# Routing of the last two chunks moved to other steps at the border between attention and experts, the last mix on VectorE, and the slot table in another PSUM bank

## The chip, the cores and the metric

One core of a Trainium2 chip runs the whole program. The metric is the device time in microseconds (us) from the start to the end of one execution; the median of three executions of the kernel before is 465.9 us.

## What is computed

N = 3327 rows of 128 numbers go through a graph attention layer and then a mixture-of-experts layer. Cut to what matters:

```
f   = layernorm(x)
Qn  = normalise(f @ Wq.T);  Kn = normalise(f @ Wk.T)
att = softmax(where(adj > 0, Kn @ Qn.T, -9e15))
x   = x + 0.5 * (att @ f) + 0.5 * f          # rows without an edge keep f

g      = layernorm(x)
logits = g @ gate_w + gate_b                 # 16 experts
top 2 of softmax(logits), made to sum to 1
x = x + sum over the two of  p * ((silu(g @ w1[e]) * (g @ w2[e])) @ w3[e])
```

## The kernel before

The rows are padded to 26 tiles of 128. **Attention** runs in G = 13 chunks of 256 rows. In each chunk a loop over 13 steps `u` takes 256 keys at a time: TensorE computes scores (`scores`), ScalarE takes exponentials (`p_hi`, and `bank` in place), VectorE makes the low half (`low_part`, L1036), and TensorE adds the products with the features (`values`). TensorE issues scores three steps ahead (`LEAD`).

**Routing** of a chunk (its "epilogue") is spread over the steps of the following two chunks. Its parts, in their order of need: VectorE's `weights` (softmax denominators), the mix of attention output and features into `x_sb` (`mix_output`, four operations, on GpSimd), VectorE's `stats`, GpSimd's power for the reciprocal deviation (L468), VectorE's `epilogue_norm` (writes `f2`, L1100), TensorE's `transpose_f2` and `gate_logits`, VectorE's `epilogue_route` and `route_end` (top two; `gap_ready`), an exponential (`gate_exp`), `epilogue_one_hot`, TensorE's `ranks`, VectorE's `tails` and `places` (row numbers), and last GpSimd's `scatter_rows`: four indirect DMAs, in two halves, that store the chunk's rows in DRAM sorted by expert. `rows_high` (ScalarE) and `low_rows` (GpSimd) fill the row buffer that they send; `free_rows` on GpSimd waits until a chunk's four stores have landed and then signals that the row buffer may be filled again.

**Experts** work on SLOTS = 67 tiles of 128 sorted rows, each tile of one expert. The first EARLY = 27 tiles hold rows of chunks 0 to 10 alone, so they can start while chunks 11 and 12 are still being routed. Which expert and which rows a tile has stands in a slot table: VectorE computes it in small steps (`count_tiles`, `sum_tiles`, `find_experts`, `find_bases`, `find_rows`, each operation waiting for the one ahead), TensorE turns it into a row (`transpose_slots`), and VectorE copies it (`copy_slots`, signal `sched_done`). The first table is made during the last chunk, the second during the early tiles. After the first, SyncE loads each tile's rows (L314) and TensorE reads the experts' numbers.

A tile passes TensorE (`transpose_rows`, L704), VectorE (`copy_rows`, L1326), TensorE (L756 to L758), ScalarE (silu, L944), VectorE (L1332), TensorE (L769), ScalarE (L947), VectorE (L1336), TensorE (L780 to L782), ScalarE (L951, `y_done`) and GpSimd (`store_rows`, L541: an indirect DMA). There are eight tile buffers: ScalarE may take the row numbers of tile i (L941) once the store of tile i - 8 has landed (`y_stored`). Each engine's queue is strictly in the order written. The routing of the chunks 11 (G - 2) and 12 (G - 1) that is still undone when the attention ends is written between the early tiles by hand, as `if i == ...` lines on each engine.

On TensorE the last scores of the last chunk use PSUM bank 4, in which the first slot table also stood, so these scores come after the table's copy:

```
if last and u == G - 3:
    pe.wait_ge(sched_done, 1)
    scores(c, G - 1)
    early.extend(load_experts(0, FIRST))
```

Of the kernel before, what the change touches and what calls it, by code (L numbers as in the profile page):

```python
# [44 lines left out]
def graph_attention_moe(nc, x, adj, Wq, Wk, gate_w, gate_b, w1, w2, w3, out):  # L45
# [16 lines left out]
    BLOCK = P // (P // E)  # L62
    PARTS = [0, 4, 14, T]
# [10 lines left out]
    with ExitStack() as ctx:  # L74
# [119 lines left out]
        slots_bank = [misc[0][0:1, 0:2 * P], misc[1][0:1, 0:2 * P]]  # L194
# [177 lines left out]
        def _(pool):  # L372
# [98 lines left out]

            def load_weights(kind, e):
# [61 lines left out]
            attention_output(c)  # L534
            free_rows(c)
# [21 lines left out]
            for t in range(EARLY):  # L557
                store_rows(t, t % 8)
                if t == 6:
                    pool.wait_ge(gap_ready, c + 1)  # L560
                    nc.gpsimd.tensor_tensor(small[:, 8, :], euler[:, :], small[:, 7, :], ALU.pow).then_inc(gate_exp, 1)
                if t == 7:
                    low_rows(c)
                if t == 11:
                    scatter_rows(c, 0)
                if t == 12:
                    scatter_rows(c, 1)
                if t == 14:
                    store_padding()
# [4 lines left out]
        def _(pe):  # L574
# [118 lines left out]
            def transpose_slots(k):  # L693

                pe.wait_ge(slots_ready, k)
                for kind in range(2):
                    last = nc.tensor.transpose(slots_bank[k - 1][:, kind * P:(kind + 1) * P], sched[:, 6 + kind:7 + kind], id32[:, :])
# [17 lines left out]
            def chunk(c, last=False):  # L715
                for u in range(G):
                    if u + LEAD < G - (1 if last else 0):
# [73 lines left out]
            for i in range(EARLY):  # L791
# [5 lines left out]
                if i == 2:  # L797
# [20 lines left out]
        def _(act):  # L818
# [134 lines left out]
            for i in range(EARLY):  # L953
# [3 lines left out]
                if i == 7:  # L957
# [12 lines left out]
        def _(dve):  # L970
# [233 lines left out]
            def copy_slots(k, first):  # L1204

                dve.wait_ge(slots_ps, k)
                nc.vector.tensor_copy(slot_table[:, :, first:P],
                                      slots_bank[k - 1].rearrange("p (k t) -> p k t", k=2)[:, :, 0:P - first]).then_inc(sched_done, 1)
# [47 lines left out]

            def epilogue_late(c, u, half):
# [14 lines left out]
            def chunk(c, last=False):  # L1272
                for u in range(G):
# [8 lines left out]
                    else:  # L1282
# [6 lines left out]
                        epilogue_step(c - 1, u, 0)  # L1289
# [4 lines left out]
                        epilogue_step(c - 1, u, 1)  # L1294
                    if last:
                        if u == 5:
                            count_tiles(rest=False)
                            sum_tiles()
# [123 lines left out]
```

## Time and profile before

| what | value |
|---|---|
| median of three executions | 465.9 us (465.68 to 467.57) |
| profiled execution, its time | 466.51 us |
| its span, first to last instruction | 464.8 us |
| TensorE busy, x4868 | 409.1 us, 88% |
| VectorE busy, x1112 | 370.6 us, 80% |
| ScalarE busy, x792 | 316.7 us, 68% |
| GpSimd busy, x350 | 273.3 us, 59% |
| mean granted TensorE clock | 0.968 |

The span and the time of the profiled execution differ by what lies around the first and last instruction. Attention takes most of the span; its last products end near 328.7 us. The first expert tile starts there, and the last tile's store is issued at 445 us, after which the results are read back and added. The border in question reaches from the last chunk (from about 305 us) to the early tiles (to about 380 us).

### The profile page before, as it was taken

To read this page: it belongs to the slowest core of one execution; us is meant where nothing else is said; L and a number is where in the kernel's file an instruction comes from. 1 tells how busy PE (TensorE), PEld (TensorE's weight loads), DVE (VectorE), ACT (ScalarE), POOL (GpSimd) and SP (SyncE) were. 2 spreads that over 40 slices of the span, in tenths; PEclk is the share of its full clock that TensorE was granted. 3 is DMA by queue.
4 is the path that set the end of the run, shared out by engine and by line. 5 is a ranking of instruction groups with operands and counts; after the bars stand their busy time and mean duration, and the time that the engine had idled before them with its cause. 6 is when DMAs were issued, how large, how long until landed. Compare 5 with 4: busy or idle time off the path is not lost.

```text
span 464.8 us, 15077 instructions
## 1 busy us (share of the span) xinstructions
PE 409.1 (88%) x4868; PEld 347.2 (75%) x4868; DVE 370.6 (80%) x1112; ACT 316.7 (68%) x792; POOL 273.3 (59%) x350
## 2 busy tenths in 40 slices
PE   1887899999999999999999999997797969999910
PEld 0555799999999999999999999997454546666600
DVE  5899979798979788888979799978666936777725
ACT  1776767686777778686867777784575648888800
POOL 4545824275757474746657574745467777766720
PEclk9999999999999999999999999999799989999965
DMA  8500479647556575657475664010222243232149
GB/s 240 213 0 3 159 260 327 237 121 246 175 187 200 168 243 165 205 197 215 159 256 169 193 183 177 23 47 24 64 66 82 79 163 99 79 84 86 37 124 316
DMA packets 43960, 70.53 MB, mean 152 GB/s; under 512 B 5066, under 2 KB 27229, under 8 KB 43796
## 3 DMA queue, kind: packets, MB, share of 16 engines
q1 hardware_dynamic: 34740, 54.00, 37.1%
q0 software_dynamic: 5776, 14.38, 8.5%
q10 hardware_dynamic: 3408, 1.70, 1.2%
q8 instruction: 19, 0.31, 0.3%
q14 instruction: 17, 0.14, 0.1%
HBM read 60.29 MB, written 10.82 MB: 153 GB/s over the span
## 4 chain that ended last, share of the span: by engine, by line
PE 53%; DVE 20%; issue 13%; ACT 5%; DMA 4%; POOL 2%; DVEq 1%; SPq 1%; POOLq 0%; ACTq 0%
PE bank L635 5%; PE bank L630 5%; PE bank L631 5%; PE o_ps L664 5%; PE bank L632 5%; PE o_ps L665 5%; PE o_ps L666 5%; DVE p_lo L1036 4%; PE bank L756 3%; PE bank L769 3%; PE bank L757 2%; PE bank L758 2%; DMA qk_hi<-expert_rows 2%; DVE mask L1029 2%; ACT bank L878 2%
## 5 line engine op out<-in xcount | busy, mean ns | idle before, releaser
L877 ACT ACTIVATE p_hi<-bank 128x512 f16<-128x512 f32 x169 | 101.1, 598 | 60.7 <-PE bank L635 59.6
L1036 DVE TENSOR_TENSOR p_lo<-bank,p_hi 128x512 f16<-128x512 f32 x169 | 115.7, 685 | 29.0 <-ACT bank L878 28.0
L664 PE MATMUL o_ps<-f_aug,p_hi 128*128 128x129 f16 x676 | 123.7, 219 | 2.3 <-DVE p_lo L1036 2.3
L665 PE MATMUL o_ps<-f_aug,p_hi 128*128 128x128 f16 x676 | 123.7, 220 | 0.0
L666 PE MATMUL o_ps<-f_aug,p_lo 128*128 128x129 f16 x676 | 123.2, 218 | 0.0
L878 ACT ACTIVATE bank<-bank 128x512 f32<-128x512 f32 x169 | 100.8, 596 | 0.0
L630 PE MATMUL bank<-qk_hi 128*128 (+1 forms) x338 | 91.9, 272 | 2.7 <-DVE mask L1029 2.7
L635 PE MATMUL bank<-id,mask 128*128 128x128 f16 x676 | 92.9, 219 | 0.0
L632 PE MATMUL bank<-qk_hi,qk_lo 128*128 (+1 forms) x338 | 92.1, 272 | 0.0
L631 PE MATMUL bank<-qk_lo,qk_hi 128*128 (+1 forms) x338 | 92.0, 272 | 0.0
L541 POOL DMA_INDIRECT expert_rows<-adj_sb,y_idx x67 | 65.3, 975 | 27.5 <-issue 23.4
L1029 DVE TENSOR_SCALAR mask<-adj_sb 128x512 f16<-128x512 int32 x169 | 78.2, 466 | 3.5 <-DMA adj_sb<-in_adj_dram 3.5
L635 PEld LDWEIGHTS bank<-id,mask 128*128 128x128 f16 x676 | 66.1, 98 | 7.7
L513 POOL DMA_INDIRECT routed_rows<-rows,row_i x52 | 54.1, 1040 | 27.0 <-DVE row_i L1160 16.2
L664 PEld LDWEIGHTS o_ps<-f_aug,p_hi 128*128 128x128 f16 x676 | 65.2, 96 | 3.2 <-DVE p_lo L1036 3.0
L666 PEld LDWEIGHTS o_ps<-f_aug,p_lo 128*128 128x128 f16 x676 | 66.4, 98 | 0.0
L665 PEld LDWEIGHTS o_ps<-f_aug,p_hi 128*128 128x128 f16 x676 | 65.4, 97 | 0.0
L491 POOL TENSOR_TENSOR rows<-f,rows 128x512 f16<-128x512 f32 x13 | 15.0, 1154 | 59.6 <-ACT rows L895 59.6
L1332 DVE TENSOR_TENSOR adj_sb<-adj_sb,bank 128x256 f32<-128x256 f32 x67 | 28.2, 420 | 11.0 <-ACT adj_sb L944 10.3
L944 ACT ACTIVATE adj_sb<-bank 128x256 f32<-128x256 f32 x67 | 25.7, 383 | 16.5 <-PE bank L758 16.3
L630 PEld LDWEIGHTS bank<-qk_hi 128*128 128x128 f16 x338 | 33.8, 100 | 3.5 <-issue 2.4
L632 PEld LDWEIGHTS bank<-qk_hi,qk_lo 128*128 128x128 f16 x338 | 32.9, 97 | 4.0
(190 smaller groups left out, 892.9 us busy)
## 6 DMA issues: line engine op xcount, KB each, us to landing
adj_sb<-in_adj_dram SPq DMA_DIRECT2D x24, 768.0 KB, 4.8
adj_sb<-in_adj_dram SPq DMA_DIRECT2D x12, 1024.0 KB
adj_sb<-in_adj_dram SPq DMA_DIRECT2D x12, 767.0 KB, 5.5
w_raw<-in_L_ffn_w_dram POOLq DMA_DIRECT2D x12, 512.0 KB, 5.9
adj_sb<-routed_rows SPq DMA_DIRECT2D x67, 65.0 KB, 1.9
out_dram<-x_sb SPq DMA_DIRECT2D x5, 320.0 KB, 5.1
qk_hi<-expert_rows SPq DMA_DIRECT2D x4, 320.0 KB, 8.0
qk_lo<-expert_rows ACTq DMA_DIRECT2D x4, 320.0 KB, 8.5
```

The lines of the kernel that those rows point to most:

```text
L541: pool.indirect_dma_start(out=expert_out[:, :], out_offset=bass.IndirectOffsetOnAxis(ap=y_idx[:, b:b + 1], axis=0), in_=y_sb[:, b, :], in_ ...
L630: nc.tensor.matmul(to, q_hi, k_hi, start=True, stop=False)
L631: nc.tensor.matmul(to, q_hi, k_lo, start=False, stop=False)
L632: nc.tensor.matmul(to, q_lo, k_hi, start=False, stop=False)
L635: last = nc.tensor.matmul(s[:, j * CH + a * P:j * CH + (a + 1) * P], mask[:, a, key:key + P], id16[:, :], start=False, stop=(a == 1))
L664: nc.tensor.matmul(o_ps[:, a, 0:D + 1], p_hi[:, b, at], f[:, 0:D + 1], start=first, stop=False)
L665: nc.tensor.matmul(o_ps[:, a, 0:D], p_hi[:, b, at], f[:, LO:LO + D], start=False, stop=False)
L666: last = nc.tensor.matmul(o_ps[:, a, 0:D + 1], p_lo[:, b, at], f[:, 0:D + 1], start=False, stop=final)
L877: nc.scalar.activation(p_hi[:, b, :], bank[b][:, :], ACT.Exp).then_inc(p_hi_done, 1)
L878: nc.scalar.activation(bank[b][:, :], bank[b][:, :], ACT.Exp).then_inc(p_done, 1)
L1029: nc.vector.tensor_scalar(mask[:, :, at], adj_sb[:, :, at], 0.0, MASKED, ALU.is_le, ALU.mult).then_inc(mask0_done if isinstance(c, int) an ...
L1036: nc.vector.tensor_tensor(p_lo[:, b, :], bank[b][:, :], p_hi[:, b, :], ALU.subtract).then_inc(p_lo_done, 1)
```

## The change

On TensorE the scores of the last step move back to their normal place and the slot table goes to the end of the other PSUM bank, `misc[1]`, shortened from 128 to 72 entries (TABLE); its transposes come at step 9 of the last chunk instead of 8, ahead of the logits in the same bank, and VectorE's copy waits for those logits. VectorE does the last chunk's steps in a function of its own, `last_step`, with the statistics and `f2` of chunk 11 ahead of the search of the slot table, and the one-hot of chunk 11 inside the chunk. `take_tiles` moves from the last chunk to early tile 6. The mix of chunk 12 goes from GpSimd to VectorE. GpSimd's `free_rows` stands behind the second early store, and the parts of the routing of chunk 12 stand one to four tiles sooner on every engine.

```diff
@@ GpSimd @@
+            def last_rstd(c):
+                pool.wait_ge(var2_ready, c + 1)
+                nc.gpsimd.tensor_tensor(small[:, 6, :], small[:, 5, :], neg_half[:, 0:2], ALU.pow).then_inc(rstd2_ready, 1)
             c = G - 1
-            attention_output(c)
-            free_rows(c)
+            scatter_rows(c - 1, 0)
+            last_rstd(c)
+            scatter_rows(c - 1, 1)
             for t in range(EARLY):
                 store_rows(t, t % 8)
-                if t == 6:
+                if t == 1:
+                    free_rows(c)
+                if t == 3:
                     pool.wait_ge(gap_ready, c + 1)
                     nc.gpsimd.tensor_tensor(small[:, 8, :], euler[:, :], small[:, 7, :], ALU.pow).then_inc(gate_exp, 1)
+                if t == 4:
+                    low_rows(c)
                 if t == 7:
-                    low_rows(c)
-                if t == 11:
                     scatter_rows(c, 0)
-                if t == 12:
+                if t == 8:
                     scatter_rows(c, 1)
-                if t == 14:
+                if t == 10:
                     store_padding()
@@ TensorE, last chunk and early tiles @@
-                    if u + LEAD < G - (1 if last else 0):
+                    if u + LEAD < G:
                         scores(c, u + LEAD)
+                        if last and u == 9:
+                            pe.wait_ge(f2t_done, c)
+                            transpose_slots(1)
                         if u == 9:
                             gate_logits(c - 1)
-                    if last and u == 8:
-                        transpose_slots(1)
-                    if last and u == G - 3:
+                    if last and u == G - 2:
                         pe.wait_ge(sched_done, 1)
-                        scores(c, G - 1)
                         early.extend(load_experts(0, FIRST))
-                if i == 2:
+                if i == 0:
                     ranks(G - 2)
-                if i == 8:
+                if i == 7:
                     gate_logits(G - 1)
-                if i == 11:
+                if i == 10:
                     ranks(G - 1)
-                if i == 21:
+                if i == 20:
                     transpose_slots(2)
@@ ScalarE, early tiles @@
-                if i == 7:
+                if i == 6:
                     rows_high(G - 1)
@@ VectorE, last chunk @@
+            def last_step(u, half):
+                at = (u, half)
+                if at == (2, 0):
+                    weights_begin(G - 2)
+                if at == (2, 1):
+                    weights_end(G - 2)
+                if at == (5, 0):
+                    stats_begin(G - 2)
+                    stats_end(G - 2)
+                if at == (6, 0):
+                    count_tiles(rest=False)
+                    sum_tiles()
+                if at == (7, 0):
+                    epilogue_norm(G - 2)
+                    find_experts()
+                if at == (8, 0):
+                    find_bases()
+                    find_rows()
+                if at == (11, 0):
+                    dve.wait_ge(logits_ps, G - 1)
+                    copy_slots(1, 0)
+                if at == (12, 0):
+                    epilogue_route(G - 2)
+                    route_end(G - 2)
+                if at == (12, 1):
+                    epilogue_one_hot(G - 2)
...
@@ VectorE, early tiles @@
                 if i == 0:
-                    epilogue_one_hot(G - 2)
                     weights_begin(G - 1)
                     weights_end(G - 1)
-                if i == 1:
                     tails_begin(G - 2)
                     tails_end(G - 2)
-                if i == 2:
+                if i == 1:
                     places_begin(G - 2)
                     places_end(G - 2)
-                if i == 3:
+                    dve.wait_ge(weights_ready, G)
+                    mix_output(G - 1, nc.vector, step)
+                if i == 2:
                     stats_begin(G - 1)
                     stats_end(G - 1)
...
+                if i == 6:
+                    take_tiles()
-                if i == 9:
+                if i == 8:
                     epilogue_route(G - 1)
                     route_end(G - 1)
```

From the one-hot of chunk 12 on, every VectorE part of the early tiles stands one tile sooner (places at 12 instead of 13, the second table's copy at 21 instead of 22).

**GpSimd, from the end of the attention on.** The names are `mix` and `x_sb` for the mix, L513 (before) and L520 (of the change) for the scatters of routed rows, L541 and L549 for the stores of expert tiles. Before:

```order
L355 TENSOR_TENSOR mix<-o_sb,small 128x256
L356 TENSOR_TENSOR keep<-f_sb,small 128x256
L357 TENSOR_TENSOR mix<-mix,keep 128x256
L358 TENSOR_TENSOR x_sb<-x_sb,mix 128x256
L513 DMA routed_rows<-rows,row_i 58752x130 x2
L468 TENSOR_TENSOR small<-small,neg_half 128x2
L513 DMA routed_rows<-rows,row_i 58752x130 x2
L541 DMA expert_rows<-adj_sb,y_idx 6656x128 x7
L561 TENSOR_TENSOR small<-euler,small 128x2
L541 DMA expert_rows<-adj_sb,y_idx 6656x128
L491 TENSOR_TENSOR rows<-f,rows 128x4x128
```

Of the change, the same place and on to the padding stores:

```order
L520 DMA routed_rows<-rows,row_i 58752x130 x2
L477 TENSOR_TENSOR small<-small,neg_half 128x2
L520 DMA routed_rows<-rows,row_i 58752x130 x2
L549 DMA expert_rows<-adj_sb,y_idx 6656x128 x4
L571 TENSOR_TENSOR small<-euler,small 128x2
L549 DMA expert_rows<-adj_sb,y_idx 6656x128
L498 TENSOR_TENSOR rows<-f,rows 128x4x128
...
L549 DMA expert_rows<-adj_sb,y_idx 6656x128 x3
L520 DMA routed_rows<-rows,row_i 58752x130 x2
L549 DMA expert_rows<-adj_sb,y_idx 6656x128
L520 DMA routed_rows<-rows,row_i 58752x130 x2
L549 DMA expert_rows<-adj_sb,y_idx 6656x128 x2
```

The four operations of the mix are gone, the power of the gate (L561, now L571) stands behind four stores instead of seven, and the last scatters and the padding behind them come four stores sooner.

**VectorE in the last chunk.** `p_lo` is the low part of each step; `grid` and `cum_f` are the last two steps of counting tiles, `f` is `f2` of chunk 11. Before:

```order
L1180 TENSOR_REDUCE cum_f<-grid 128x16
L1036 TENSOR_TENSOR p_lo<-bank,p_hi 128x512
L1086 BN_STATS stats<-x_sb 128x6 x2
L1092 BN_AGGR mean_var<-stats 128x2 x2
L1095 TENSOR_SCALAR small<-mean_var 128x2
L1184 TENSOR_SCALAR done_e<-cum_f,part_f 128x16
...
L1202 TENSOR_SCALAR sched<-sched 128x1
L1036 TENSOR_TENSOR p_lo<-bank,p_hi 128x512
L1100 TENSOR_SCALAR f<-x_sb,mean_var,small 128x128 x2
L1036 TENSOR_TENSOR p_lo<-bank,p_hi 128x512 x2
```

Of the change:

```order
L1097 BN_STATS stats<-x_sb 128x6 x2
L1103 BN_AGGR mean_var<-stats 128x2 x2
L1106 TENSOR_SCALAR small<-mean_var 128x2
L1047 TENSOR_TENSOR p_lo<-bank,p_hi 128x512
...
L1191 TENSOR_REDUCE cum_f<-grid 128x16
L1047 TENSOR_TENSOR p_lo<-bank,p_hi 128x512
L1111 TENSOR_SCALAR f<-x_sb,mean_var,small 128x128 x2
L1195 TENSOR_SCALAR done_e<-cum_f,part_f 128x16
```

`f` now stands behind the low part of step 7 instead of step 8, and ahead of the twelve small operations that search the table instead of behind them.

**VectorE at the first early tiles.** `mask<-bank` is `copy_rows`, the first one of tile 0, the second of tile 1. Of the change:

```order
L1353 COPY mask<-bank 128x256
L1159 TENSOR_TENSOR row_of<-misc,next_row 128x32
L1165 TENSOR_TENSOR next_row<-next_row,misc 128x16
L1166 TENSOR_TENSOR row_pick<-one_hot,row_of 128x64
L1169 TENSOR_REDUCE row_f<-row_pick 128x4
L1171 CAST row_i<-row_f 128x4
L357 TENSOR_TENSOR mix<-o_sb,small 128x256
L358 TENSOR_TENSOR keep<-f_sb,small 128x256
L359 TENSOR_TENSOR mix<-mix,keep 128x256
L360 TENSOR_TENSOR x_sb<-x_sb,mix 128x256
L1359 TENSOR_TENSOR adj_sb<-adj_sb,bank 128x256
```

Before, these five operations of the places stood behind the row copy of tile 2, and no mix was on this engine; now they and the mix stand between the row copy of tile 1 and the gating (L1359) of tile 0.

## Rows read from the trace of the kernel before

**Rows 1.** Page: clock in 40 slices of 11.6 us; tile loads with median time to landing.

```profile
PEclk9999999999999999999999999999799989999965
adj_sb<-routed_rows SPq DMA_DIRECT2D x67, 65.0 KB, 1.9
```

**Rows 2.** TensorE, timeline: start, us, line, operation, count [idle before, releaser].

```profile
318.14 0.23 PE L664 MATMUL o_ps<-f_aug,p_hi 128*128 128x129 f16 x1 [0.77 <-DVE p_lo L1036]
320.88 0.44 PE L672 MATMUL misc<-id,f 128*128 128x128 f32 x2 [1.88 <-DVE f L1100]
...
327.87 0.23 PE L664 MATMUL o_ps<-f_aug,p_hi 128*128 128x129 f16 x1 [1.32 <-DVE p_lo L1036]
...
328.56 0.27 PE L704 MATMUL bank<-id,adj_sb 128*128 128x128 f16 x2
```

**Rows 3.** VectorE, timeline, last chunk.

```profile
312.20 0.68 DVE L1036 TENSOR_TENSOR p_lo<-bank,p_hi 128x512 f16<-128x512 f32 x1
...
315.14 0.47 DVE L1086 BATCH_NORM_STATS2 stats<-x_sb 128x6 f32<-128x128 f32 x2
...
319.47 1.35 DVE L1100 TENSOR_SCALAR f<-x_sb,mean_var,small 128x128 f32<-128x128 f32 x2
...
323.14 0.41 DVE L1207 CAST slot_table<-bank 1x256 int32<-1x256 f32 x1 [1.12 <-PE bank L697]
...
327.12 0.69 DVE L1036 TENSOR_TENSOR p_lo<-bank,p_hi 128x512 f16<-128x512 f32 x1 [1.84 <-ACT bank L878]
```

**Rows 4.** SyncE, timeline: the first load of a tile.

```profile
324.57 0.36 SPq L314 DMA_DIRECT2D adj_sb<-routed_rows  x1
```

**Rows 5.** VectorE, timeline, early tiles.

```profile
329.41 0.19 DVE L1127 TENSOR_TENSOR one_hot_sum<-one_hot 128x32 f16<-128x32 f32 x1
...
334.22 0.19 DVE L1148 TENSOR_TENSOR row_of<-misc,next_row 128x32 f32<-128x32 f32 x1 [0.70 <-PE misc L691]
...
335.04 0.17 DVE L1160 CAST row_i<-row_f 128x4 int32<-128x4 f32 x1
...
339.16 0.60 DVE L1100 TENSOR_SCALAR f<-x_sb,mean_var,small 128x128 f32<-128x128 f32 x2 [1.37 <-POOL small L468]
...
346.72 0.16 DVE L1115 TENSOR_TENSOR small<-top_v 128x2 f32<-128x2 f32 x1
```

**Rows 6.** ScalarE, timeline: last attention output, first tile's result, tile 23's row numbers.

```profile
330.42 0.36 ACT L882 COPY o_sb<-o_ps 128x258 f32<-128x258 f32 x1
...
336.77 0.37 ACT L951 ACTIVATE adj_sb<-o_ps,y_gate 128x128 f32<-128x128 f32 x1
...
378.73 0.19 ACT L941 COPY y_idx<-adj_sb 128x1 int32<-128x1 int32 x1 [4.50 <-DMA expert_rows<-adj_sb,y_idx]
```

**Rows 7.** GpSimd, timeline, from the last weights to tile 28's store.

```profile
319.43 2.55 POOL L485 TENSOR_TENSOR w_lo<-w_raw,w_hi 128x256 f16<-128x256 f32 x4
...
336.02 1.07 POOL L513 DMA_INDIRECT routed_rows<-rows,row_i  x1 [1.45 <-DVE row_i L1160]
...
338.38 0.74 POOL L468 TENSOR_TENSOR small<-small,neg_half 128x2 f32<-128x2 f32 x1
...
340.71 0.96 POOL L513 DMA_INDIRECT routed_rows<-rows,row_i  x1 [0.30 <-issue]
344.26 0.99 POOL L541 DMA_INDIRECT expert_rows<-adj_sb,y_idx  x1 [2.59 <-ACT y_gate L942]
...
375.28 0.97 POOL L541 DMA_INDIRECT expert_rows<-adj_sb,y_idx  x1 [0.30 <-issue]
...
390.62 0.97 POOL L541 DMA_INDIRECT expert_rows<-adj_sb,y_idx  x1 [0.33 <-issue]
392.02 0.97 POOL L541 DMA_INDIRECT expert_rows<-adj_sb,y_idx  x1 [0.43 <-issue]
```

**Rows 8.** Windows: stretch, length, each engine's busy us (count), clock, DMA share, GB/s.

```profile
360.00:365.00 5.00, 4.84 (x38) 2.47 (x36) 4.66 (x19) 3.31 (x15) 3.83 (x4) 1.00 0.29 90
400.00:410.00 10.00, 10.00 (x97) 6.87 (x95) 7.49 (x22) 8.78 (x36) 6.80 (x8) 1.00 0.30 82
```

More of the change, by code:

```diff
@@ L62, in graph_attention_moe @@
     BLOCK = P // (P // E)
+    TABLE = SLOTS + -SLOTS % 8
     PARTS = [0, 4, 14, T]
@@ L193, in graph_attention_moe @@
         f2t_bank = misc[1][:, 0:CH]
-        slots_bank = [misc[0][0:1, 0:2 * P], misc[1][0:1, 0:2 * P]]
+        slots_bank = misc[1][0:1, 512 - 2 * TABLE:512]
+        assert CH + P // 2 + 3 * E <= 512 - 2 * TABLE and EARLY + TABLE <= P
         logits_bank, rank_bank = misc[1][:, CH:CH + 2 * E], misc[1][:, CH + P // 2:CH + P // 2 + 3 * E]
@@ L696, in transpose_slots @@
                 for kind in range(2):
-                    last = nc.tensor.transpose(slots_bank[k - 1][:, kind * P:(kind + 1) * P], sched[:, 6 + kind:7 + kind], id32[:, :])
+                    last = nc.tensor.transpose(slots_bank[:, kind * TABLE:(kind + 1) * TABLE], sched[0:TABLE, 6 + kind:7 + kind],
+                                               id32[0:TABLE, 0:TABLE])
                 last.then_inc(slots_ps, 1)
@@ L1206, in copy_slots @@
                 dve.wait_ge(slots_ps, k)
-                nc.vector.tensor_copy(slot_table[:, :, first:P],
-                                      slots_bank[k - 1].rearrange("p (k t) -> p k t", k=2)[:, :, 0:P - first]).then_inc(sched_done, 1)
+                nc.vector.tensor_copy(slot_table[:, :, first:first + TABLE],
+                                      slots_bank.rearrange("p (k t) -> p k t", k=2)).then_inc(sched_done, 1)
             def take_tiles():
@@ L1255, in epilogue_step @@
                     route_end(c)
+            def last_step(u, half):
[24 more added lines that the diff above has]
+                    epilogue_one_hot(G - 2)
+                    assert k[0] == DVE_EP, k[0]
             def epilogue_late(c, u, half):
@@ L1288, in chunk @@
                             epilogue_late(c - 2, u, 0)
-                        epilogue_step(c - 1, u, 0)
+                        last_step(u, 0) if last else epilogue_step(c - 1, u, 0)
                         if not last:
@@ L1293, in chunk @@
                             epilogue_late(c - 2, u, 1)
[L1294 to L1298, printed above, removed]
-                        if u == 6:
-                            find_experts()
-                            find_bases()
-                        if u == 7:
-                            find_rows()
-                        if u == 10:
-                            copy_slots(1, 0)
-                        if u == 11:
-                            take_tiles()
+                        last_step(u, 1) if last else epilogue_step(c - 1, u, 1)
             dve.wait_ge(consts, 1)
```

23 lines of the change are left out of this document (11 added, 12 removed).

## The prediction

> **What bounds the kernel now.** I read the page first, for the clock [rows 1], then the timelines of TensorE, VectorE and GpSimd over the border, and last the chain of waits backwards from the end. From tile 24 or so TensorE sets the pace: over 400 to 410 us it is busy all the time [rows 8], and the stores follow each other every 1.40 us (392.02 - 390.62) with 0.43 us idle on GpSimd [rows 7]. Whatever the border gains there moves the end one for one, since after it nothing is left but 40 odd tiles at that pace.
>
> Ahead of that the pace is GpSimd's. From its first tile store at 344.26 to that of tile 15 at 375.28 [rows 7] its queue never runs empty: 15 stores, the power and the low rows of chunk 12, four scatters and three padding stores in 31.0 us, an issue being 0.97 us and 0.30 of idle. That it decides is shown by tile 23: ScalarE waits 4.50 us for the landing of tile 15's store and goes on at 378.73 [rows 6], 3.45 us after that store was issued. So three things are to be read: when GpSimd starts on tile stores, what delays it from there, and behind which store the scatters and the padding stand. What comes ahead of that start is a chain: end of attention, places of chunk 11, its scatter, its landing.
>
> **The last chunk.** Before, TensorE stands 0.77 us for the low part of step 7, 1.88 us for `f2`, 1.32 us for the low part of step 12 [rows 2]. From step 5 on, VectorE is the late one. Low part 5 ends at 312.9 [rows 3]. Between that and the statistics at 315.14 lie low part 6 (0.7) and the tile counting, so the counting is 2.26 - 0.7 = 1.6 us. In the new order, counted from 312.9: statistics, five small operations, 1.0 (the pitch of small ones is 0.2: five places from 334.22 to 335.21 [rows 5], with a little more for the long ones); low part 6, 0.7; counting, 1.6; low part 7, 0.7: 316.9. TensorE no longer waits for it, as it is free at 318.14 - 0.77 = 317.4. Then `f2`: 0.6 (the pair at 339.16 [rows 5]) to 1.35 (the pair at 319.47 [rows 3], beside GpSimd's subtractions at 319.43 [rows 7]); at its new place GpSimd scatters, so I take 0.6. It is there at 317.5, and the transposes start at 318.1, right behind `values` of step 7, instead of 320.88: 2.8 us earlier. The power that `f2` needs is no obstacle: GpSimd has it ready between its two scatter halves, at about 316.4.
>
> Twelve search operations (2.5) and low parts 8 and 9 (1.4) bring VectorE to 321.2 to 321.4; `values` 9 (0.7), slot transposes and logits (0.8) follow on TensorE to 322.8; copy of the table (0.4), 323.2; low part 12 (0.7), 323.9. Last products from 323.9 instead of 327.87: **the attention ends 4.0 us earlier**. Its scores had been computed long before, and since 0.35 us at most of the 4.0 belongs to the table (323.2 against 323.14 + 0.41), the load of tile 0 hardly moves. Issued at 324.57 [rows 4], landing 1.9 later [rows 1], it was hidden; now it comes at about 326.3 while TensorE is free at 324.6. So a new wait of 1.7 us stands there and tile 0 starts at 326.4 against 328.56: 2.1 earlier.
>
> **From there to the places of chunk 11.** ScalarE's copy of the last output comes 3.3 us behind the start of low part 12 (327.12 to 330.42 [rows 3, 6]); a gate exponential and a table load lie between, unchanged. New: 326.5 to 326.8. The one-hot of chunk 11 ends 2.5 behind low part 12 (329.60, with a row copy in it), new 325.5: ahead of tile 0 on TensorE, so the ranks follow its transposes at once. VectorE then does row copy 0 (0.3), weights (four, 0.8), tails (three, 1.2), row copy 1 (0.2) and places (five, 1.0) from 326.8: 330.2 with gaps, instead of 335.21. **5.0 us earlier.** What went is a row copy, the gating of tile 0, and the wait for ranks of 0.70 [rows 5].
>
> **To the first store.** A scatter starts 0.8 us behind the places (335.21 to 336.02 [rows 5, 7]): 331.0, first half done at 333.4. The mix on VectorE is not in this trace. Lower bound 0.2 us each, the pitch of small operations: 0.8; upper bound 0.69 each, a 128x512 operation for one of 128x256 [rows 3]: 2.8. I take 0.45 each, 1.8, nearer the size's half. Behind it the gating of tile 0 and a row copy (0.7) and statistics (1.0): 333.7. Power, 333.8 to 334.6; second half of the scatter, 0.2 and 2.4: 337.0; first store at 337.3. Before, from the first scatter to the first store took 344.26 - 336.02 = 8.2 us, of which 2.59 are the wait of `free_rows` for the landing [rows 7]; now 6.3. It isn't 2.6 less, since the power waits 0.4 us for the mix. `free_rows` is hidden by two stores (2.5 us against 2.3 of landing); without that cover its rest would come back. The first tile's result was ready at 336.77 [rows 6]; it comes about 1.5 earlier. **The first store is 6.9 us earlier.**
>
> By the Trainium skill ("SBUF — State Buffer", Who interferes with whom) a VectorE instruction with two SBUF inputs contends with a GpSimd one that reads SBUF, one blocking the other for its whole length; the mix has two SBUF inputs and runs beside a scatter. The trace neither shows such a pair nor rules it out; by that rule the sum would be some 2 us worse (rival 1 works that out from rows).
>
> **Behind the first store.** The power of chunk 12's gate now stands behind four stores, at 337.3 + 5.1 = 342.4. VectorE's gap was there 7.6 us after `f2` (339.16 to 346.72 [rows 5]); `f2` comes at 336.7 now (no wait of 1.37), the routing stands one tile sooner (-1.4), `take_tiles` is new in between (six operations, 0 to 1.2): 343.0. Bounds 342.4 (no wait) to 343.8. Price: 0.6. Scatter of chunk 12 at 351: its places, at tile 12 on VectorE, come at 349 to 350, hidden with 1 us to spare. The padding stands ahead of store 11 instead of 15. Store 11 is 31.0 - 4 x 1.27 = 25.9 us behind the first; tile 19 goes on 3.45 later, and tile 23 four tiles of 1.40 (5.6) after that. Before, four stores of 1.27 (5.1) took their place. Price: 0.5.
>
> **The sum:** -6.9 + 0.6 + 0.5 = -5.8 us. The span goes from 464.8 to 459.0, the profiled 466.51 to 460.7. The median before is 0.6 lower than this execution, 465.9, which gives 460.1; I say 460.3. A measurement tells about 0.5%, 2.3 us, from no change.
>
> **Rivals.**
> 1. *The routing of chunk 12 isn't ready when GpSimd gets to it.* Lead over the result, the gap and the places is thin: about 1.5, 0, and 1 us. If each is late by a microsecond, or the mix's upper bound holds (+1.0), the gain is 2.5 to 4.5: about 462.5. A third way to the same time: mix and scatter half (331.0 to 333.4) exclude each other, the statistics come some 2 us later, 462.3. Against that: the pair of `f2` at 339.16 took 0.60 beside a scatter, and only 1.35 beside subtractions [rows 3, 5, 7]. (This is what the rule of the Trainium skill above would make of the mix.)
> 2. *VectorE becomes the bound.* Between 360 and 365 us it is busy 4.66 of 5 [rows 8], and it gets 1.8 of mix and 1.2 of `take_tiles`. If it alone set the pace of the early tiles, only its 2.1 us of earlier start less 3.0 would count, plus the waits it loses (1.37 and 0.70 at least): 1.2 gained, 465, no difference to tell. Against it: with the padding moved, tile 19 has to wait till 367, and VectorE's share up to there is some 4 us short of that.
> 3. *Slower.* GpSimd's queue is in order, so the power that waits for the gap holds every store behind it, and through the eight buffers ScalarE's tile 12 and later. It decides when the gap comes later than 342.4 + 6.9 - 0.5 = 348.8; for 0.5% slower, after 351. `f2` to gap would have to take 14 us instead of 7.6. Result: 468.5. I see nothing that makes it.
> 4. *More:* the wait at the padding leaves TensorE idle for some 4 us in both kernels, and the granted clock averages 0.8 in its slice and 0.7 in the one of the first tiles, a mix of 2.4 and 1.2 GHz, against 0.9 or more elsewhere up to the end of the tiles [rows 1]. 0.2 of a slice of 11.6 us is 2.3 us at most. Should the clock stay up, that is gained on top: 458.
>
> **Chances.** Forecast (456.5 to 462) 0.62, rival 1 0.2, rival 2 0.08, rival 3 0.05, rival 4 0.05. The range 457.8 to 464.2 leaves out the end of rival 2, rival 3 and the far edges. Faster by over 0.5% (under 463.6): 0.87; same 0.08; slower 0.05.
>
> **What would show it.** TensorE's `f2` transposes of chunk 11 directly behind `values` 7; a new idle of 1 to 2 us before its first row transposes, waiting for a load; the mix at 330 to 332 on VectorE; GpSimd's first tile store near 337.3, tile 15's near 369, a power that waits under 1 us; ScalarE's long wait at tile 19 instead of 23, ending near 367; 1.40 us a tile behind it. The prediction is wrong if the first store comes later than 340, if GpSimd stands idle for more than 1 us between it and tile 15's, or if the tiles between 19 and 27 take more than 1.4 us each apart from the low clock.

## The result and the profile after

| | change | before | ratio (95%) |
|---|---|---|---|
| first measurement, medians | 461.23 us (459.34 to 461.97) | 466.74 us (465.68 to 468.19) | 0.985 (0.981 to 0.989) |
| measured again, with rival variants | 460.0 us (459.34 to 461.93) | 468.16 us (465.75 to 470.75) | 0.982 (0.979 to 0.985) |
| profiled execution | 461.97 us, span 460.3 | 466.51 us, span 464.8 | |

The change is 1.5 to 1.8% faster; forecast were 460.3 us and 457.8 to 464.2. The medians are 5.5 us apart in the first measurement and 8.2 in the second. The profiled execution lost 4.5 us, not 5.8. It was the slowest of its measurement both times (461.97 and 461.93 us), so the timelines below show the change at its slow end.

The page of the change: busy time by engine, the granted clock in 40 slices of 11.5 us, and the stores of tiles.

```profile
PE 406.1 (88%) x4868; PEld 347.5 (75%) x4868; DVE 371.7 (81%) x1116; ACT 316.4 (69%) x792; POOL 271.4 (59%) x346
...
PEclk9999999999999999999999999999989989999975
...
L549 POOL DMA_INDIRECT expert_rows<-adj_sb,y_idx x67 | 65.9, 983 | 26.7 <-issue 23.9
```

Four instructions (the mix) went from GpSimd to VectorE; their numbers on the other engines are unchanged. Where the clock row of before had a dip to 7 at the first tiles and one to 8 behind the padding stores [rows 1], there are now two to 8.

TensorE's timeline (start, us, line, operation, [idle before, releaser]) answers to [rows 2]: `f2` of chunk 11, the products of steps 9 and 12, tile 0, the gating of tile 0, and the place where tile 19 is held.

```profile
318.29 0.39 PE L682 MATMUL misc<-id,f 128*128 128x128 f32 x2
...
321.87 0.23 PE L674 MATMUL o_ps<-f_aug,p_hi 128*128 128x129 f16 x1 [0.74 <-DVE p_lo L1047]
...
324.46 0.22 PE L674 MATMUL o_ps<-f_aug,p_hi 128*128 128x129 f16 x1
...
326.58 0.28 PE L715 MATMUL bank<-id,adj_sb 128*128 128x128 f16 x2 [1.28 <-DMA adj_sb<-routed_rows]
...
331.56 0.44 PE L780 MATMUL bank<-id,adj_sb 128*128 128x128 f32 x2 [2.02 <-DVE adj_sb L1359]
...
334.21 0.63 PE L767 MATMUL bank<-w_hi,mask 128*128 x1
...
369.45 0.44 PE L780 MATMUL bank<-id,adj_sb 128*128 128x128 f32 x2 [3.25 <-DVE adj_sb L1359]
...
372.74 0.63 PE L767 MATMUL bank<-w_hi,mask 128*128 x1
...
374.77 0.38 PE L767 MATMUL bank<-w_hi,mask 128*128 x1
```

The wait of 1.88 us for `f2` is gone. A new one of 1.28 us for the load of tile 0 stands in the place that the forecast gave it, and one of 2.02 us that it did not have: the gating of tile 0 is queued behind the mix on VectorE. A little behind each of the two long waits, from about 333.3 to 336.7 us and from 370.8 to 374.2, the same product takes 0.63 us instead of 0.38: TensorE at 1.2 instead of 2.4 GHz.

VectorE, answering to [rows 3, 5]: `f2` in the last chunk, the table's copy, the border.

```profile
317.09 0.79 DVE L1111 TENSOR_SCALAR f<-x_sb,mean_var,small 128x128 f32<-128x128 f32 x2
...
323.29 0.29 DVE L1218 CAST slot_table<-misc 1x144 int32<-1x144 f32 x1 [0.28 <-PE misc L688]
323.51 0.67 DVE L1047 TENSOR_TENSOR p_lo<-bank,p_hi 128x512 f16<-128x512 f32 x1
...
327.79 0.16 DVE L1145 TENSOR_SCALAR small<-small 128x2 f32<-128x2 f32 x1
...
329.27 0.17 DVE L1171 CAST row_i<-row_f 128x4 int32<-128x4 f32 x1
329.35 0.42 DVE L357 TENSOR_TENSOR mix<-o_sb,small 128x256 f32<-128x256 f32 x1
...
330.75 0.43 DVE L360 TENSOR_TENSOR x_sb<-x_sb,mix 128x256 f32<-128x256 f32 x1
331.09 0.41 DVE L1359 TENSOR_TENSOR adj_sb<-adj_sb,bank 128x256 f32<-128x256 f32 x1
...
342.84 0.16 DVE L1126 TENSOR_TENSOR small<-top_v 128x2 f32<-128x2 f32 x1
...
344.32 1.98 DVE L1138 TENSOR_TENSOR one_hot_sum<-one_hot 128x32 f16<-128x32 f32 x1
```

The low part of step 12 starts 3.6 us sooner (327.12 before), the row numbers of chunk 11 are there 5.8 sooner (335.04 before), and the mix is four times 0.42 to 0.45.

ScalarE, answering to [rows 6]: last attention output, results of tiles 0 to 3, row numbers of tile 19.

```profile
326.42 0.36 ACT L893 COPY o_sb<-o_ps 128x258 f32<-128x258 f32 x1
...
334.24 0.37 ACT L962 ACTIVATE adj_sb<-o_ps,y_gate 128x128 f32<-128x128 f32 x1 [0.38 <-PE o_ps L793]
...
336.80 0.37 ACT L962 ACTIVATE adj_sb<-o_ps,y_gate 128x128 f32<-128x128 f32 x1 [0.27 <-PE o_ps L793]
...
368.37 0.19 ACT L952 COPY y_idx<-adj_sb 128x1 int32<-128x1 int32 x1 [4.58 <-DMA expert_rows<-adj_sb,y_idx]
```

GpSimd, answering to [rows 7], from the scatter of chunk 11 to tile 15's store.

```profile
330.26 1.07 POOL L520 DMA_INDIRECT routed_rows<-rows,row_i  x1 [5.79 <-DVE row_i L1171]
...
332.67 0.73 POOL L477 TENSOR_TENSOR small<-small,neg_half 128x2 f32<-128x2 f32 x1
...
334.94 0.96 POOL L520 DMA_INDIRECT routed_rows<-rows,row_i  x1 [0.30 <-ACT y_gate L953]
336.20 1.00 POOL L549 DMA_INDIRECT expert_rows<-adj_sb,y_idx  x1 [0.30 <-issue]
338.02 0.99 POOL L549 DMA_INDIRECT expert_rows<-adj_sb,y_idx  x1 [0.82 <-ACT y_gate L953]
...
340.85 0.97 POOL L549 DMA_INDIRECT expert_rows<-adj_sb,y_idx  x1 [0.55 <-ACT y_gate L953]
343.09 0.72 POOL L571 TENSOR_TENSOR small<-euler,small 128x2 f32<-128x2 f32 x1 [1.26 <-DVE small L1126]
344.00 1.04 POOL L549 DMA_INDIRECT expert_rows<-adj_sb,y_idx  x1 [0.20 <-ACT y_gate L953]
345.07 1.17 POOL L498 TENSOR_TENSOR rows<-f,rows 128x512 f16<-128x512 f32 x1
...
350.24 1.03 POOL L549 DMA_INDIRECT expert_rows<-adj_sb,y_idx  x1 [0.65 <-issue]
...
364.63 0.98 POOL L549 DMA_INDIRECT expert_rows<-adj_sb,y_idx  x1 [0.30 <-issue]
...
369.76 0.98 POOL L549 DMA_INDIRECT expert_rows<-adj_sb,y_idx  x1 [0.30 <-ACT y_gate L953]
```

The first tile store comes at 336.20 instead of 344.26, tile 15's at 369.76 instead of 375.28. So the queue starts 8.1 us sooner and 2.5 of these are gone by tile 15: 0.82, 0.55, 1.26 and 0.65 us of waits stand where it had 0.30 or nothing. The profile puts the first two down to the tiles' results, the third to the gap; for the 0.65, ahead of tile 7's store, it names no other engine. ScalarE's long wait is at tile 19 now, 3.74 us behind the start of store 11 (368.37 - 364.63).

Windows of the change (stretch, length, busy us of PE, PEld, DVE, ACT, POOL with counts, clock, DMA share, GB/s):

```profile
334.00:345.00 11.00, 10.80 (x90) 7.54 (x89) 8.55 (x35) 8.05 (x34) 7.24 (x8) 0.88 0.27 74
...
369.00:380.00 11.00, 10.55 (x83) 7.30 (x83) 6.88 (x22) 7.86 (x35) 8.28 (x9) 0.84 0.32 91
400.00:410.00 10.00, 10.00 (x93) 6.76 (x92) 7.52 (x23) 8.78 (x37) 7.03 (x8) 1.00 0.31 84
```

TensorE is full again from 369 on, but at a clock of 0.84 there.

To compare kernels whose attention took a little more or less, the table counts from ScalarE's copy of chunk 11's output at the start of the last chunk (305.48 us before, 305.88 in the change). "Last" is tile 66's store.

| us from that copy | tile 0 | row numbers | first store | gap of chunk 12 | store 15 | last | end |
|---|---|---|---|---|---|---|---|
| before | 23.1 | 29.6 | 38.8 | 41.2 | 69.8 | 139.5 | 159.3 |
| change | 20.7 | 23.4 | 30.3 | 37.0 | 63.9 | 134.3 | 154.4 |
| last chunk alone | 20.6 | 25.2 | 34.4 | 37.4 | 65.4 | 135.1 | 155.0 |
| border alone | 23.1 | 27.5 | 34.4 | 40.8 | 67.7 | 135.6 | 155.5 |
| change, mix on GpSimd (first, second) | 20.5, 20.6 | 23.6, 23.7 | 30.9, 31.0 | 34.8, 35.0 | 61.7, 61.8 | 129.6, 130.5 | 149.4, 150.6 |
| same, low rows on VectorE | 20.6 | 23.5 | 30.9 | 34.9 | 60.3 | 129.3 | 149.5 |

### The profile page after: what moved, and what is told of

The parts are those of the page before. It is cut to its first block, busy times and chain, and to the rows that moved or that the text cites. A ratio compares the mean times of both kernels' runs of the same rounds, so it can differ in the third digit from the quotient of the medians.

```text
span 460.3 us, 15080 instructions
## 1 busy us (share of the span) xinstructions
PE 406.1 (88%) x4868; PEld 347.5 (75%) x4868; DVE 371.7 (81%) x1116; ACT 316.4 (69%) x792; POOL 271.4 (59%) x346
## 4 chain that ended last, share of the span: by engine, by line
PE 52%; DVE 22%; issue 12%; DMA 5%; ACT 4%; POOL 1%; SPq 1%; DVEq 1%; POOLq 0%; ACTq 0%
PE bank L645 5%; PE bank L640 5%; PE o_ps L674 5%; PE bank L642 5%; PE o_ps L675 5%; PE bank L641 5%; PE o_ps L676 5%; DVE p_lo L1047 4%; PE bank L767 3%; PE bank L780 3%; PE bank L769 2%; PE bank L768 2%; DMA qk_hi<-expert_rows 2%; DVE mask L1040 2%; ACT bank L889 2%
## 5 line engine op out<-in xcount | busy, mean ns | idle before, releaser
L549 POOL DMA_INDIRECT expert_rows<-adj_sb,y_idx x67 | 65.9, 983 | 26.7 <-issue 23.9
L520 POOL DMA_INDIRECT routed_rows<-rows,row_i x52 | 53.9, 1036 | 31.5 <-DVE row_i L1171 20.5
L1359 DVE TENSOR_TENSOR adj_sb<-adj_sb,bank 128x256 f32<-128x256 f32 x67 | 28.1, 419 | 11.4 <-ACT adj_sb L955 10.3
```

The costliest lines, as they stand in the source:

```text
L549: pool.indirect_dma_start(out=expert_out[:, :], out_offset=bass.IndirectOffsetOnAxis(ap=y_idx[:, b:b + 1], axis=0), in_=y_sb[:, b, :], in_ ...
```

## The experiments

All ratios are to the kernel before, from five rounds each, in three sets that each ran on one chip.

### The last chunk alone

The order of the last chunk, the bank and the table of the change, with `take_tiles` at early tile 6; everything else behind the attention as before.

```diff
@@ GpSimd @@
-            scatter_rows(c - 1, 0)
-            last_rstd(c)
-            scatter_rows(c - 1, 1)
+            attention_output(c)
+            free_rows(c)
@@ ScalarE, TensorE, VectorE, early tiles: steps as before @@
```

> The last chunk of the change (order of VectorE's steps, one-hot of chunk 11 inside it, table in the other bank) with everything behind the attention at its old tile, the mix on GpSimd; take_tiles at early tile 6. Theory Q (GpSimd's queue decides; what counts is when its tile stores start): the attention ends 4 us earlier, tile 0 starts 2 us earlier, since its load waits for the table; the first store and the end follow by those 2 us only. Gain 2 to 2.5 us. Theory A (the end of the attention passes through whole): gain 4 us, and the border alone gives the rest of 1 to 2.

462.1 us, ratio 0.988 (0.984 to 0.991). Its GpSimd timeline:

```profile
332.75 1.07 POOL L520 DMA_INDIRECT routed_rows<-rows,row_i  x1 [1.35 <-DVE row_i L1168]
...
337.38 0.96 POOL L520 DMA_INDIRECT routed_rows<-rows,row_i  x1 [0.30 <-issue]
340.92 0.99 POOL L548 DMA_INDIRECT expert_rows<-adj_sb,y_idx  x1 [2.59 <-ACT y_gate L950]
342.22 0.99 POOL L548 DMA_INDIRECT expert_rows<-adj_sb,y_idx  x1 [0.30 <-issue]
```

The wait of 2.59 us for the landing is there as before, the first store is 4.4 us sooner, and store 15 (4.4) and the last one (4.4) as well: nothing of it was given back. Theory A had 4 us, theory Q 2 to 2.5; the medians are 5.5 apart (467.6 before). This is most of the gain.

### The border alone

The last chunk as before, everything behind it as in the change (`take_tiles` stays in the last chunk).

```diff
@@ TensorE, last chunk @@
-                        if last and u == 9:
-                            pe.wait_ge(f2t_done, c)
-                            transpose_slots(1)
...
+                    if last and u == 8:
+                        transpose_slots(1)
@@ VectorE, last chunk @@
-                        last_step(u, 0) if last else epilogue_step(c - 1, u, 0)
+                        epilogue_step(c - 1, u, 0)
```

> The last chunk as before, the border of the change (mix of chunk 12 on VectorE, free_rows two stores on, routing one to four tiles sooner). Theory Q: the attention ends at 328.5 as before, the first store comes 5 to 6 us earlier than before all the same, but behind it GpSimd waits for the results of tiles and for the gap as in the change; gain 2.5 to 3.5 us. Theory A: gain 1 to 1.5 us.

465.05 us, ratio 0.996 (0.994 to 0.998): the medians are 2.6 us apart, at the low end of theory Q and little more than the 2.3 us (0.5%) that the forecast took for no change. The profiled execution took 462.92 us, 2.1 less than the median, so its line in the table flatters it. GpSimd:

```profile
340.12 1.00 POOL L547 DMA_INDIRECT expert_rows<-adj_sb,y_idx  x1 [0.30 <-issue]
342.22 0.99 POOL L547 DMA_INDIRECT expert_rows<-adj_sb,y_idx  x1 [1.10 <-ACT y_gate L950]
```

Its first store is 4.4 us sooner too, half of the 8.5 that both parts bring. But then the second store waits 1.10 us for its tile's result, and at store 15 only 2.1 are left. The border moved GpSimd ahead of those who feed it.

### The mix back on GpSimd, twice

```diff
-            scatter_rows(c - 1, 0)
-            last_rstd(c)
-            scatter_rows(c - 1, 1)
+            attention_output(c)
@@ VectorE, i == 1 @@
-                    dve.wait_ge(weights_ready, G)
-                    mix_output(G - 1, nc.vector, step)
```

> The change with the mix of chunk 12 back on GpSimd, ahead of the scatter of chunk 11. Theory Q as the trace of the change shows it: GpSimd is idle for 5.8 us ahead of that scatter, the weights are there at 327.9, the mix takes 2.9 us, so the scatter starts about 1 us later; stores 1 to 3 wait for results and for the gap anyway, and VectorE is relieved of 1.8 us, so the time is that of the change within 0.5 us. Rival (taking the mix off GpSimd is what bought the gain): 2.5 to 3 us slower than the change.

> The change with the mix of chunk 12 back on GpSimd, once more, so that it stands beside the others of this set. Expected at its ratio from the first time, 0.978, some 2 to 3 us below the change.

457.04 us, 0.978 (0.975 to 0.981), and again 458.5 us, 0.981 (0.978 to 0.984): 2.9 us below the variant with `free_rows` first of its set, 1.7 below the variant of its set that has the mix behind the gating. The change itself ran in neither set; these two stand in for it, as their ratios (0.984 both) are the change's within the intervals. Neither the same time nor a slower one, as the two theories had it, came out. GpSimd in the first:

```profile
326.81 0.61 POOL L357 TENSOR_TENSOR mix<-o_sb,small 128x256 f32<-128x256 f32 x1 [3.31 <-DVE small L1090]
...
329.88 1.07 POOL L520 DMA_INDIRECT routed_rows<-rows,row_i  x1 [0.16 <-issue]
...
335.77 1.00 POOL L547 DMA_INDIRECT expert_rows<-adj_sb,y_idx  x1 [0.30 <-issue]
337.07 0.99 POOL L547 DMA_INDIRECT expert_rows<-adj_sb,y_idx  x1 [0.30 <-ACT adj_sb L960]
...
340.64 0.74 POOL L569 TENSOR_TENSOR small<-euler,small 128x2 f32<-128x2 f32 x1
```

The mix fits into the time in which GpSimd otherwise waits 5.79 us for the row numbers, and holds the first store up by 0.5 to 0.7 us only. The waits at the second store and at the gate's power are gone, and store 15 comes 2.1 us sooner. The move to VectorE cost time; the rest of the change brought it.

### The mix on VectorE, behind the gating of tile 0

Is it the place ahead of the gating, or the 1.8 us of work?

```diff
@@ VectorE, i == 1 @@
-                    mix_output(G - 1, nc.vector, step)
...
                 gate_and_split(i, i % 8)
+                if i == 1:
+                    mix_output(G - 1, nc.vector, step)
```

> The change, with the mix still on VectorE, but behind the gating of tile 0 instead of ahead of it. Theory G (the mix does harm since tile 0's gating waits behind it and TensorE with it, so that it falls to 1.2 GHz): the gating comes 1.8 us sooner, the first results too, and 1 to 2 us of the 3 that the mix on GpSimd gains come back, 0.981 or less. Theory W (VectorE's 1.8 us of work as such delay everything on it up to the gap): gap and end stay as in the change, 0.984.

460.16 us, 0.984 (0.981 to 0.987), as the change. The power of the gate waits as long as before:

```profile
343.01 0.72 POOL L571 TENSOR_TENSOR small<-euler,small 128x2 f32<-128x2 f32 x1 [1.26 <-DVE small L1126]
```

TensorE stood all the same: 1.48 us for the row copy that now came behind the mix (331.88), where it had stood 2.02 for the gating. So the place ahead of the gating is not the cause; the work on VectorE is, or something that it sets off. Part of that may be the clock: in six of the seven profiles that have the whole change and the mix on VectorE, the granted clock fell to 0.50 over part of the 22 to 32 us behind the copy above; with the mix on GpSimd that happened in one of four. Another part may be `one_hot_sum` of chunk 12, which takes 0.19 us as a rule: it took 1.98 or 1.99 in five of those seven and in none of the four, and TensorE stood 1.15 to 1.18 us behind it. It can't be all: with `free_rows` first and with the late positions below it took 0.19, and neither version is faster than the rest. No run takes these parts apart.

### `free_rows` first, or GpSimd's late positions kept

```diff
@@ first kernel @@
             scatter_rows(c - 1, 1)
+            free_rows(c)
...
-                if t == 1:
-                    free_rows(c)
@@ second kernel: the five steps as before @@
-                if t == 3:
+                if t == 6:
                     pool.wait_ge(gap_ready, c + 1)
...
-                if t == 10:
+                if t == 14:
                     store_padding()
```

> The change with the wait and signal of free_rows back ahead of the first store. It puts 2.3 us of waiting back into GpSimd's queue. If the queue is full from the first store on, as predicted, the time is 2.3 us above that of the change; if stores 1 to 3 and the power of the gate wait for results and for the gap anyway (waits of 0.8, 0.55 and 1.26 us in the trace of the change), most of it is hidden, and 0 to 0.8 us come out.

> The change, with chunk 12's power, low rows, scatters and padding on GpSimd back behind stores 6, 7, 11, 12 and 14 as before (it had 3, 4, 7, 8 and 10); the other engines as in the change. Theory Q (GpSimd's queue from its first store): the first store stays 8.5 us earlier than before, relative to the start of the last chunk, the wait of 1.26 us for the gap is gone and stores 0 to 15 take 31 to 32 us; tile 23 instead of 19 stands still, the end comes 0 to 3 us sooner than the change. Rival (the earlier places of chunk 12's routing carry a part of the gain): 1 us or more slower than the change.

`free_rows` first: 459.93 us, 0.984 (0.981 to 0.987). Its first store is 2.0 us later (32.3 against 30.3 in the table's count), yet store 15 is at 63.3, no later than in the change: from the first to that one its queue takes 31.0 us, as in the kernel before, and the waits for results and for the gap are gone. Late positions: 460.33 us, 0.982 (0.978 to 0.985), against 460.0 for the change in the same set. Store 7 is there 1.8 sooner (42.4 against 44.2) and tile 23 is held again, but store 15 comes at 64.2. Both edits are worth nothing that can be measured: what GpSimd wins at its start it waits for later.

### The padding stores apart, or the big one last

One of the three padding stores writes 16 rows from each of 128 partitions, 1.06 MB (2048 rows of 130 words); the others are small. The second kernel is built on the one with the mix on GpSimd.

```diff
@@ first kernel: one padding store each, the big one first @@
-                if t == 10:
-                    store_padding()
+                if t in (10, 12, 14):
+                    store_padding((10, 12, 14).index(t))
@@ second kernel: order within store_padding @@
-                pool.indirect_dma_start(out=routed[:, :].rearrange("(b r) n -> b (r n)", r=BLOCK), ...)
                 for j in range(2):
...
+                pool.indirect_dma_start(out=routed[:, :].rearrange("(b r) n -> b (r n)", r=BLOCK), ...)
```

> The change, with its three padding stores one each behind tile stores 10, 12 and 14 instead of three behind store 10. Theory L (what the stand at tile 19 costs is more than its place in the queue: the landing of store 11 takes 3.7 us instead of 2.3 beside the big padding store, and TensorE, idle for over 3 us, comes back at 1.2 GHz): the stand is split, store 11 lands in 2.5 us or tile 19 isn't held alone, no slice with a low clock near 370 us, 1.5 to 3 us faster than the change. Theory Q alone (number of issues ahead of a store): the same number of issues, gain below 0.5 us.

> The kernel with the mix on GpSimd, with the big padding store (16 rows for each partition) issued last of the three instead of first. Theory P (the store of tile 11 lands only when the big one's transfer, some 6 us from its issue, is through; the two small issues ahead of it hide 2.6 us of that): tile 11's store follows it at once and lands in 5 to 6 us instead of 2.3, tile 19 goes on about 2.5 us later, 2 to 3 us slower than the kernel with the mix on GpSimd. Rival (only the number of issues counts): no difference.

Apart: 460.27 us, 0.982 (0.979 to 0.986), no change. GpSimd and, in a second piece, ScalarE of this kernel:

```profile
361.35 0.96 POOL L558 DMA_INDIRECT routed_rows<-pad_rows,pad_idx  x1 [0.30 <-ACT adj_sb L964]
362.61 0.99 POOL L549 DMA_INDIRECT expert_rows<-adj_sb,y_idx  x1 [0.30 <-issue]
```

```profile
368.51 0.19 ACT L954 COPY y_idx<-adj_sb 128x1 int32<-128x1 int32 x1 [4.16 <-DMA expert_rows<-adj_sb,y_idx]
```

Store 11 goes out 1.26 us behind the big one and lets ScalarE go on 5.9 us after its start, against 3.74 in the change: what it won by going sooner it lost again. With the big one last, 459.63 us, 0.983 (0.980 to 0.987), 1.1 above its base (458.5): less than what can be told apart, and its store 11, 1.27 behind the big one, let ScalarE go on after 3.7 us (362.97 to 366.67), not 5.9; in its base, three issues behind the big one, it was 2.3 (363.50 to 365.81). Why 3.7 and 5.9 differ at the same distance is open.

The 3.74 us of the change are no fixed price either. With all three padding stores ahead, the next tile store let ScalarE go on after 3.45 us in the kernel before, 3.74 and 3.57 in the two profiles of the change and 3.99 with the last chunk alone, but after 2.3 to 2.6 in the eight other profiles of that order. TensorE fell to 1.2 GHz behind this wait in those four and in none of the eight.

### `take_tiles` later

```diff
-                if i == 6:
+                if i == 10:
                     take_tiles()
```

> The change, with the six operations of take_tiles at early tile 10 instead of 6, behind the routing of chunk 12. Theory Q with the gap on the path: the gap comes about 1 us sooner, GpSimd's wait of 1.26 us ahead of the power shrinks to 0.3, and the end comes 0.5 to 1 us sooner. If that wait is made up later, no difference.

460.91 us, 0.985 (0.981 to 0.988), against 460.0 of the change in its set: no gain. In the profiled execution the gap is 1.8 us sooner (35.1) and store 15 at 62.9, but the clock stayed at 1.00 over the border in it, so this can't be put down to `take_tiles`. It does show that without the clock's fall the mix on VectorE still leaves store 15 about 1 us behind that of the mix on GpSimd (61.8). The waits for results and for the gap are 0.35 us or less in it; but `one_hot_sum` took 1.99, and the scatter of chunk 12 waits for its places, which the forecast had 1 us early:

```profile
351.56 0.96 POOL L520 DMA_INDIRECT routed_rows<-rows,row_i  x1 [1.36 <-DVE row_i L1171]
```

### The low rows of chunk 12 on VectorE, mix on GpSimd

```diff
@@ GpSimd @@
-                if t == 4:
-                    low_rows(c)
@@ VectorE @@
+                if i == 10:
+                    dve.wait_ge(rows_hi_ready, G)
+                    dve.wait_ge(dest_steps, 2 * (G - 1))
+                    nc.vector.tensor_tensor(rows_lo, f2_twice, rows_hi, ALU.subtract).then_inc(rows_lo_ready, 1)
+                    nc.vector.tensor_copy(rows[:, :, D + 1].bitcast(I32), dest_i[:, :, :].rearrange("p a k -> p (a k)")).then_inc(dest_steps, 2)
```

> The kernel with the mix on GpSimd, with the low rows of chunk 12 (a 128x512 subtraction and a small copy) on VectorE at early tile 10 instead of on GpSimd behind store 4; the last update of the row numbers, which nobody reads, is left out. Theory Q: GpSimd's queue is shorter by the 1.9 us from store 4 to store 5, tile stores from there on and the end come 1 to 1.9 us sooner. Rival (VectorE is the bound by now): it gets 0.9 us more and the time is the same or up to 1 us worse.

457.81 us, 0.979 (0.976 to 0.983), 0.7 under its base. Store 15 comes 1.5 us sooner (60.3 against 61.8), the last one 1.2. The medians do not tell the two apart. The kernels with the mix on GpSimd, the low rows on either engine, are the fastest tried, at 0.978 to 0.981 of the kernel before; in both sets their medians lie below that of every version with the mix on VectorE.

## Why the prediction was right, and where its terms were off

**Last chunk.** Right in its mechanism. `f2`, due at 317.5, was there at 317.9 (317.09 + 0.79), its transposes ran at 318.29 for 318.1; the table's copy ended at 323.6 for 323.2. Low part 9 was late by 0.4 us, and TensorE stood 0.74 for it. The last products, due from 323.9 and 4.0 us sooner, began at 324.46, 3.4 sooner in the trace and 3.8 in the table's count, as those of steps 10 and 11 were still ahead of them. The new wait at the first load was 1.28 us for 1.7, and tile 0 started at 326.58 for 326.4. The chunk alone gave 0.988.

**Places of chunk 11.** Forecast 330.2, measured 329.4. The tails took 0.55 us (327.79 to 328.34), not 1.2. The 1.2 came from the kernel before, where two of the three took longer beside GpSimd's mix:

```profile
331.69 0.61 DVE L1134 TENSOR_SCALAR small<-small 128x2 f32<-128x2 f32 x1
...
332.53 0.45 DVE L1141 TENSOR_TENSOR rows<-small,rows 128x2 f32<-128x2 f32 x1
```

Each ended within 0.02 us of an operation of the mix (331.67 + 0.61 and 332.35 + 0.61). In the change the mix is gone from GpSimd, and both take 0.16. The second has two SBUF inputs, so the trace did hold a pair of the kind that the forecast says it doesn't show.

**Mix.** Four times 0.42 to 0.45 us for 0.45. It ran from 329.35 to 331.18, and a scatter was issued from 330.26: no lengthening. The rule of the Trainium skill ("SBUF — State Buffer", Who interferes with whom) stands behind rival 1's third case, and by the trace it did not reach the mix beside the issue of an indirect DMA. The second of the two rows above fits it, and `one_hot_sum` in part: it took 1.98 us instead of 0.19 and ended with GpSimd's 128x512 subtraction (345.07, 1.17 long), but it had begun 0.75 us ahead of that, during the issue of a store (344.00). What held it until then the trace does not show. But the mix had a price that the forecast charged only to the power: TensorE stood 2.02 us at the gating of tile 0. With the mix on GpSimd the kernel is 1.7 to 2.9 us faster than the versions beside it that have it on VectorE.

**First store: the term of -6.9 was -8.1 (-8.5 in the table's count).** 0.8 of that are the places, 0.4 the shorter way from scatter to store (5.94 us for 6.3).

**GpSimd from there to store 15: the term of +0.6 was +2.5.** This is the step that failed, and by the prediction's own sign: GpSimd was not to stand idle for more than 1 us between its first store and tile 15's, and it stood 1.26. The gap came at 342.84 as forecast (343.0), so the power waited 1.26, since the stores ahead of it were sooner than planned. Besides, store 1 waited 0.82 and store 3 0.55 for their tiles' results, and store 7 0.65 for something that the profile doesn't name. The forecast took the queue as never empty behind its first store because it never was before [rows 7]. Before, the first store came 7.5 us behind the first tile's result (344.26 - 336.77) and GpSimd had a backlog; now only 2.0 (336.20 - 334.24), and TensorE, at 1.2 GHz from about 333.3 to 336.7, fed it too slowly. The border alone shows the same: 4.4 at the first store, 2.1 at store 15. That a later start costs nothing there is shown by `free_rows` first. How much is waited for varies with the execution: with the clock up, in the profile of `take_tiles` later, these waits were 0.35 us or less.

**Behind it: +0.5 was +0.7 to the last store.** Tile 19 was held instead of 23 and went on at 368.37 for 367. Store 15 was issued at 369.76 for 369. The landing behind the padding took 3.74 for 3.45. TensorE fell to 1.2 GHz for some 3.4 us after it had stood 3.25; rival 4's hope that the clock would stay up didn't come true in this execution, though it did in others of the variants. Then 1.40 us a tile, as said.

**The sum** in the table's count: -8.5 + 2.5 + 0.7 = -5.2 at the last store, 4.9 at the end; the attention ahead took 0.4 longer in this execution, hence -4.5 against -5.8. The first term was 1.6 us too small and the second 1.9, so the one miss hid most of the other. That the total came out so near is luck only in part: what the queue starts sooner than its feeders is waited for, and so the two misses go together. Rival 2 (VectorE the bound, 465) and rival 3 (slower) did not come; rival 1 is the nearest to what held the gain back, by the thin leads it named for the results and the gap.

**Open:** how much of the mix's price is VectorE's own time, how much the held `one_hot_sum`, and how much the clock's fall that TensorE's wait may invite. The one profile with the mix on VectorE whose clock stayed up had `take_tiles` moved as well.

## What to carry to other kernels

An in-order queue that never runs empty may do so only because it starts late. Before crediting an earlier start one for one to the end, compare when its feeders are ready with when it would ask: here 2.5 of the 8.1 us were waited for. And work is moved off an engine only if that engine is short of time just there: GpSimd stood idle 5.8 us where the mix had been, while the mix on VectorE held up TensorE's first tiles.

## What the runs showed of the hardware that was not expected

- A small store issued 1.26 us behind an indirect store of 1.06 MB let its waiter go on after 5.9 us in one kernel and 3.7 in another. With two small padding stores in between it was 3.45 to 3.99 in four profiles and 2.3 to 2.6 in eight, against a median to landing of 2.3 for the change's six tile stores between 360 and 370 us. A large store in the queue can delay the small ones behind it, by an amount that these runs don't fix.
- Twice in the change's profile TensorE was at 1.2 GHz (0.63 us for 0.38) shortly after it had stood idle for 2.02 and 3.25 us. The profile of the change with `take_tiles` later stood the same 2.02 us at the border and stayed at full clock; three of the four with the mix on GpSimd had no such stretch at the border either.
- Small VectorE operations beside GpSimd's operations of the mix took 0.45 and 0.61 us for 0.16 and ended with them. `one_hot_sum` took 1.98 for 0.19, ended with GpSimd's subtraction and had begun 0.75 us ahead of it. VectorE's mix beside GpSimd's issue of an indirect DMA: 0.43 to 0.45 us, against 0.42 clear of it.
